# One tower layer on one core: order of the transposes in a late slot, of the first stores and loads, and of the last products

**Profile.** One profiled execution on the slowest core, in us unless ns is written; L12 is line 12 of the kernel. 1 busy time (PEld: TensorE's weight loads), 2 busy tenths in 40 slices (PEclk: granted clock), 3 DMA queues, 4 the chain that ended last, 5 costly groups with the idle time before them and its releaser, 6 DMA issues.

```text
span 439.3 us, 12462 instructions
## 1 busy us (share of the span) xinstructions
PE 407.6 (93%) x5040; PEld 373.3 (85%) x5040; DVE 264.2 (60%) x684; ACT 176.8 (40%) x360; POOL 91.7 (21%) x124
## 2 busy tenths in 40 slices
PE   7999987979998999899989998999999998979977
PEld 3998876969988899889988998999889998869876
DVE  1136567575758766685848574857486756782421
ACT  0113531433373336433653356233824373245332
POOL 3041532220212122210312131202221212221110
PEclk9999995868999999999999999999999999968999
DMA  7977645342443233431453154305432344310000
GB/s 248 388 211 235 199 108 131 86 118 74 107 100 93 62 70 99 106 87 35 108 117 79 40 126 101 96 23 127 94 85 54 81 102 99 78 32 1 26 1 25
DMA packets 43689, 44.49 MB, mean 101 GB/s; under 512 B 27008, under 2 KB 35728, under 8 KB 43632
## 3 DMA queue, kind: packets, MB, share of 16 engines
q1 hardware_dynamic: 42144, 42.72, 37.2%
q10 hardware_dynamic: 1456, 0.95, 0.8%
q0 software_dynamic: 32, 0.02, 0.1%
HBM read 20.11 MB, written 15.23 MB: 80 GB/s over the span
## 4 chain that ended last, share of the span: by engine, by line
PE 52%; issue 26%; DVE 7%; POOL 6%; DMA 3%; SPq 3%; ACT 2%; POOLq 0%; DVEq 0%; ACTq 0%
PE work_ps L890 10%; PE work_ps L848 9%; PE work_ps L736 8%; PE ot_ps L834 4%; PE work_ps L694 4%; PE pt_ps L816 3%; PE work_ps L750 3%; POOL arena_p L625 3%; PE work_ps L762 3%; PE s_ps L804 2%; POOL h_bo L601 2%; DVE arena_r L1142 2%; PE work_ps L760 2%; PE work_ps L876 2%; DMA arena_r<-in_pix 2%
## 5 line engine op out<-in xcount | busy, mean ns | idle before, releaser
L625 POOL TENSOR_TENSOR arena_p<-arena_p,precip 85x340 f32<-85x340 f32 x64 | 48.0, 750 | 243.4 <-DVE precip L1176 243.4
L967 ACT ACTIVATE arena_p<-shifted 85x340 f32<-85x340 f32 x64 | 30.4, 485 | 82.4 <-DVE shifted L1165 82.3
L1174 DVE TENSOR_REDUCE psums<-arena_p 85x4 f32<-85x340 f32 x64 | 31.4, 490 | 48.3 <-ACT arena_p L967 48.3
L1142 DVE TENSOR_TENSOR arena_r<-work_ps,rel_bias 106x508 f32<-106x508 f32 x64 | 40.8, 681 | 27.8 <-PE work_ps L762 23.4
L848 PE MATMUL work_ps<-w_o,arena_o 128*114 128x192 f32 (+1 forms) x288 | 52.1, 336 | 1.6 <-ACT arena_o L985 1.6
L976 ACT COPY arena_p<-pt_ps 85x340 f32<-85x340 f32 x64 | 27.9, 436 | 58.7 <-PE pt_ps L816 58.6
L890 PE MATMUL work_ps<-w_out,hid 128*114 128x192 f32 (+1 forms) x288 | 50.2, 328 | 0.6 <-ACT hid L998 0.6
L848 PEld LDWEIGHTS work_ps<-w_o,arena_o 128*114 128x114 f32 (+1 forms) x288 | 47.8, 183 | 2.1 <-issue 1.9
L890 PEld LDWEIGHTS work_ps<-w_out,hid 128*114 128x114 f32 (+1 forms) x288 | 46.0, 178 | 0.9 <-issue 0.8
L816 PE MATMUL pt_ps<-ident,arena_p 85*85 85x85 f32 x256 | 33.0, 253 | 8.6 <-POOL arena_p L625 7.1
L760 PE MATMUL work_ps<-p_sb,q_sb 64*64 64x127 f32 x512 | 36.2, 280 | 3.0 <-ACT q_sb L949 2.6
(11 more groups left out here) (117 smaller groups left out, 832.9 us busy)
## 6 DMA issues: line engine op xcount, KB each, us to landing
r_scratch<-arena_r SPq DMA_DIRECT2D x64, 127.0 KB
arena_r<-r_scratch SPq DMA_DIRECT2D x32, 212.5 KB
arena_v<-v_tiles SPq DMA_DIRECT2D x16, 240.0 KB
arena_v<-in_w SPq DMA_DIRECT2D x4, 576.0 KB, 10.7
arena_v<-v_tiles SPq DMA_DIRECT2D x16, 144.0 KB
arena_r<-in_pix SPq DMA_DIRECT2D x2, 768.0 KB, 7.6
r_scratch<-arena_r SPq DMA_DIRECT2D x32, 43.7 KB
out_h<-y_sb SPq DMA_DIRECT2D x16, 85.5 KB
```

Source lines behind the costliest of these rows:

```text
L625: nc.gpsimd.tensor_tensor(probn[:, buf], prob[:, buf], precip[:, buf].unsqueeze(2).to_broadcast([T, HH, T]), ALU.mult).then_inc(probn_done, 1)
L1142: nc.vector.tensor_tensor(raw_sb[0:LATE_AT + LATE_T, n % RAW_RING, :, half, :], ps[0:LATE_AT + LATE_T, 0:HH * RW].rearrange("p (h w) -> p ...
L1174: nc.vector.reduce_sum(psums[:, buf], prob[:, buf], AX.X).then_inc(sum_done, 1)
```

**Old kernel.**

- time, median of 3: 439.48 us
- the profiled execution's own time: 441.45 us
- its span in the profile: 439.3 us
- TensorE matmul busy (PE): 407.6 us, 93%
- VectorE busy (DVE): 264.2 us, 60%
- ScalarE busy (ACT): 176.8 us, 40%
- GpSimd busy (POOL): 91.7 us, 21%

**Computes.**

```python
def reference(x, cls_tok, W0, b0, W1, b1, W2, b2, Wq, Wk, Wv, Wrk, r_w_bias, r_r_bias, Wo, bo, in_weight, in_bias, out_weight):
    # x: 32 images of 64 x 64 x 3; patches of 8, 16 and 32 pixels give 64 + 16 + 4 tokens of 192 numbers
    h = tok(x, ...)                                            # patches @ W + b for each size, one after the other
    h = concatenate([cls_tok, h], axis=1)                      # 85 tokens in each image
    xn = layernorm(h)
    q, k, v = xn @ Wq * K ** -0.5, xn @ Wk, xn @ Wv            # 8 heads of 64, values of 96
    rel = relative_shift((q + r_r_bias) @ (pos_emb @ Wrk).T)   # row t of the product is shifted by t
    attn = softmax((q + r_w_bias) @ k.T + rel)
    h = h + (attn @ v) @ Wo + bo
    return h + gelu(layernorm(h) @ in_weight.T + in_bias) @ out_weight   # 768 hidden numbers
```

**Change tried.**

- In slot 6 of the iterations 1 to 6, TensorE's transposes of probabilities (and ScalarE's copy of them) come after the dense products of parts 0 and 1 instead of ahead of them.
- In the prologue TensorE makes the bands of images 0 and 1 ahead of the `v` products. SyncE's queue stores both bands, loads both, then moves the values of tiles 0 and 1, stores band 2, moves tile 2, loads band 2. The semaphore of stored bands is split in two, one for each buffer.
- The coarse pixels come in four loads instead of two, the first ahead of the token biases, and each middle tile waits for its own.
- In the last quad the second layer norm, `x2t` and `up` are no longer cut into two parts: `up` has 340 columns once. `down` of tile 1 of the quad before leaves slot 7 and stands after the last value products, `down` of tile 2 after the last `wo`. The last quad's `h1` lies in `xn`.
- In `qk` and `up` the product with `w_lo` comes second and the one with `x_lo` third, and the first waits for `x_hi` alone.

```diff
-    (7, 0): [("down", 1)],
 }
 LAST_WO = (7, 1)
-TAIL = [("down", NQ - 2, 2), ("wo", NQ - 1, 1), ("wo", NQ - 1, 2), ("x2t", NQ - 1, 0)]
+TAIL = [("wo", NQ - 1, 1), ("down", NQ - 2, 1), ("wo", NQ - 1, 2), ("down", NQ - 2, 2), ("x2t", NQ - 1, 0)]
 TAIL += [("up", NQ - 1, m) for m in range(MH)]
-TAIL += [("down", NQ - 1, 0), ("x2t", NQ - 1, 1)]
-TAIL += [("up", NQ - 1, MH + m) for m in range(MH)]
-TAIL += [("down", NQ - 1, 1), ("down", NQ - 1, 2)]
-TAIL_NORM2 = {("wo", NQ - 1, 1): (0, 1), ("wo", NQ - 1, 2): (2,), ("x2t", NQ - 1, 0): (3,)}
+TAIL += [("down", NQ - 1, j) for j in range(len(TILES))]
+TAIL_NORM2 = {("wo", NQ - 1, 1): (0, 1), ("wo", NQ - 1, 2): (2, 3)}
 GELU_AT = {q: 5 for q in range(1, NQ)}
 QUAD_OF = {"norm1": 2, "xt": 1, "qk": 1, "v": 1, "bias": 1, "wo": -1, "norm2": -1, "x2t": -1, "up": -1, "down": -1}
-PROLOGUE = ([("qk", 0, m) for m in range(2 * QM)] + [("rel", 0, 0)] + [("v", 0, j) for j in range(len(TILES))]
-            + [("xt", 1, 0), ("rel", 0, 1)])
+PROLOGUE = ([("qk", 0, m) for m in range(2 * QM)] + [("rel", 0, 0), ("rel", 0, 1)]
+            + [("v", 0, j) for j in range(len(TILES))] + [("xt", 1, 0)])
...
-    return slot % 2 == 0 and not edge(q)
+    return slot % 2 == 0 and not edge(q) and slot != GELU_AT[q] + 1
...
+        rows1 = [h1] * (NQ - 1) + [xn]
...
+            sp.dma_start(w_tok1, ins["w1"]).then_inc(ld["w1"], 16)
+            sp.dma_start(pix[:, 0], ins["pix"][:, 0]).then_inc(ld["pix0"], 16)
             sp.dma_start(b_tok[:, :, :], ins["b_tok"]).then_inc(ld["btok"], 16)
-            sp.dma_start(w_tok1, ins["w1"]).then_inc(ld["w1"], 16)
-            for part in range(2):
-                subs = slice(2 * part, 2 * part + 2)
-                sp.dma_start(pix[:, subs], ins["pix"][:, subs]).then_inc(ld[f"pix{part}"], 16)
+            for sub in range(1, SUB):
+                sp.dma_start(pix[:, sub], ins["pix"][:, sub]).then_inc(ld[f"pix{sub}"], 16)
...
-            def move_values(q, par):
-
-                wait(sp, ot_full, (q - 1) * G)
-                if q == 1:
-                    sp.wait_ge(w_split, 6)
+            def move_values(q, par, tiles):
+
+                if tiles[0] == 0:
+                    wait(sp, ot_full, (q - 1) * G)
+                    if q == 1:
+                        sp.wait_ge(w_split, 6)
...
+                    if j not in tiles:
+                        continue
...
-            def skew(q, img):
+            def store_band(q, img):
...
-                sp.wait_ge(raw_wr, RAW_LANDED * (n + 1))
+                                 raw[LATE_AT + a - EARLY_T:LATE_AT + b - EARLY_T]).then_inc(raw_wr[n % RAW_RING], 16)
+
+            def load_band(q, img):
+
+                n = q * G + img
+                sp.wait_ge(raw_wr[n % RAW_RING], RAW_LANDED * (n // RAW_RING + 1))
...
+            def skew(q, img):
+
+                store_band(q, img)
+                load_band(q, img)
...
-            skew(0, 0)
-            move_values(0, 0)
-            skew(0, 1)
+            store_band(0, 0)
+            store_band(0, 1)
+            load_band(0, 0)
+            load_band(0, 1)
+            move_values(0, 0, (0, 1))
+            store_band(0, 2)
+            move_values(0, 0, (2,))
+            load_band(0, 2)
+            skew(0, 3)
             for q in range(NQ):
-                skew(q, 2)
-                skew(q, 3)
+                if q > 0:
+                    skew(q, 2)
+                    skew(q, 3)
                 if q + 2 < NQ:
                     load_quad(q + 2, q % 2)
                 if q + 1 < NQ:
-                    move_values(q + 1, (q + 1) % 2)
+                    move_values(q + 1, (q + 1) % 2, range(len(TILES)))
                     skew(q + 1, 0)
...
-                passes_of = [(w_hi, x_hi), (w_hi, x_lo), (w_lo, x_hi), (w_bhi, x_b), (w_blo, x_b)]
+                passes_of = [(w_hi, x_hi), (w_lo, x_hi), (w_hi, x_lo), (w_bhi, x_b), (w_blo, x_b)]
                 for p, (w, x) in enumerate(passes_of):
-                    if i == 0 and p in (0, 3):
-                        evacuated(pe, "xt", q, 0, p // 3)
+                    if i == 0 and p == 0:
+                        pe.wait_ge(x_hi_done, 2 * q + 1)
+                    if i == 0 and p in (2, 3):
+                        evacuated(pe, "xt", q, 0, p - 2)
...
+            def x2t(q, par, _):
+                pe.wait_ge(ln2_step, (q + 1) * 9)
...
-                passes_of = [(w_hi, x2_hi), (w_hi, x2_lo), (w_lo, x2_hi), (w_bhi, x2_b), (w_blo, x2_b)]
+                passes_of = [(w_hi, x2_hi), (w_lo, x2_hi), (w_hi, x2_lo), (w_bhi, x2_b), (w_blo, x2_b)]
                 for i, (w, x) in enumerate(passes_of):
-                    if m == 0 and i in (0, 3):
-                        evacuated(pe, "x2t", q, part, i // 3)
-                    last = nc.tensor.matmul(bank[:, cols], w[:, c:c + 128], x[:, cols], start=(i == 0),
+                    if m == 0 and i == 0:
+                        pe.wait_ge(x2_hi_done, 2 * q + 1)
+                    if m == 0 and i in (2, 3):
+                        evacuated(pe, "x2t", q, 0, i - 2)
+                    last = nc.tensor.matmul(bank[:, 0:NT], w[:, c:c + 128], x[:, :], start=(i == 0),
                                             stop=(i == len(passes_of) - 1))
...
-                for kind, quad, n in TAIL[:2]:
+                for kind, quad, n in TAIL[:1]:
                     work[kind](quad, quad % 2, n)
                 probs_transpose(lagged(q, par, 1, LAG_PROBS))
                 weighted_values(lagged(q, par, 2, LAG_VALUES))
-                for kind, quad, n in TAIL[2:]:
+                for kind, quad, n in TAIL[1:]:
```

More of the change, by code:

```diff
@@ L113, in tile_parts @@
     return [(0, len(TILES))] if q < NQ - 1 else [(0, len(TILES) - 1), (len(TILES) - 1, len(TILES))]
-def columns(a, b):
-    return slice(TILES[a][0], TILES[b - 1][0] + TILES[b - 1][1])
 LAG_SUMS, LAG_PROBS, LAG_VALUES = 1, 2, 3
@@ L372, in build @@
         ld = {n: sem("ld_" + n) for n in (
-            "w0", "fine0", "fine", "late", "pix0", "pix1", "w1", "w20", "w21", "w22", "w23", "btok", "qk", "v", "rk", "rwb",
+            "w0", "fine0", "fine", "late", "pix0", "pix1", "pix2", "pix3", "w1", "w20", "w21", "w22", "w23", "btok", "qk", "v", "rk", "rwb",
             "o", "in", "bin", "out", "const")}
@@ L389, in build @@
         rel_bias_done = sem("rel_bias_done")
-        raw_wr = sem("raw_wr")
+        raw_wr = [sem(f"raw_wr{r}") for r in range(RAW_RING)]
         rel_ld = [sem(f"rel_ld{r}") for r in range(REL_RING)]
@@ L522, in skew @@
                 for a, b in R_WRITES[0]:
-                    sp.dma_start(r_early[n, a:b], raw[a:b]).then_inc(raw_wr, 16)
+                    sp.dma_start(r_early[n, a:b], raw[a:b]).then_inc(raw_wr[n % RAW_RING], 16)
                 for a, b in R_WRITES[1]:
                     sp.dma_start(r_late[n, a - EARLY_T:b - EARLY_T],
-                                 raw[LATE_AT + a - EARLY_T:LATE_AT + b - EARLY_T]).then_inc(raw_wr, 16)
-                sp.wait_ge(raw_wr, RAW_LANDED * (n + 1))
+                                 raw[LATE_AT + a - EARLY_T:LATE_AT + b - EARLY_T]).then_inc(raw_wr[n % RAW_RING], 16)
+            def load_band(q, img):
+                n = q * G + img
+                sp.wait_ge(raw_wr[n % RAW_RING], RAW_LANDED * (n // RAW_RING + 1))
                 for half in range(2):
@@ L675, in _ @@
                     pe.wait_ge(ld["w1"], 16)
-                    pe.wait_ge(ld["pix0"], 16)
-                if i == FIRST_MID + 2:
-                    pe.wait_ge(ld["pix1"], 16)
+                if kind == "mid":
+                    pe.wait_ge(ld[f"pix{t}"], 16)
                 if i == LARGE + 1:
@@ L850, in wo @@
                 last.then_inc(full, 1)
[L852 to L856, removed]
+            def x2t(q, par, _):
+                pe.wait_ge(ln2_step, (q + 1) * 9)
+                banks = [take("x2t", q, 0, k) for k in range(KC)]
                 for k, (row, rows) in enumerate(((0, KA), (KA, KB))):
                     bank, full = banks[k]
-                    for j in range(a, b):
-                        t0, tokens = TILES[j]
+                    for j, (t0, tokens) in enumerate(TILES):
                         last = nc.tensor.transpose(bank[0:rows, t0:t0 + tokens], x2[0:tokens, j, row:row + rows],
@@ L863, in x2t, with up @@
                     last.then_inc(full, 1)
-            def up(q, par, n):
-                part, m = divmod(n, MH)
-                cols = columns(*tile_parts(q)[part])
+            def up(q, par, m):
                 c = WIN + m * 128
-                bank, full = take("up", q, n)
+                bank, full = take("up", q, m)
                 if m == 0:
                     pe.wait_ge(w_split, 6)
-                passes_of = [(w_hi, x2_hi), (w_hi, x2_lo), (w_lo, x2_hi), (w_bhi, x2_b), (w_blo, x2_b)]
+                passes_of = [(w_hi, x2_hi), (w_lo, x2_hi), (w_hi, x2_lo), (w_bhi, x2_b), (w_blo, x2_b)]
                 for i, (w, x) in enumerate(passes_of):
-                    if m == 0 and i in (0, 3):
```

(34 more changed lines are left out.)

**After the run.**

| | before | after |
|---|---|---|
| time, median of 4 | 440.71 us (438.77 to 443.11) | 428.79 us (426.73 to 430.29) |
| profiled execution's own time | 441.45 us | 430.29 us |
| its span | 439.3 us | 428.4 us |

A forecast was written before the change was run, and what follows sets the result against it. TensorE, busy 93% of the span, was taken as the bound. Gains of 1.5 + 7.5 + 6 + 3 + 1 = 19 us off 439.5 gave about 421 us, 8 times in 10 between 412 and 430.

The forecast's parts named there:

- two middle terms: Gains in the first iteration, 7.5 us, and in slot 6 of six iterations, 6 us.
- both ends: Gains at the kernel's start, 1.5 us, and at its end, net 3 us.
- First iteration: Image 1's scores come late behind value moves; both bands first recovers TensorE idle and half-clock time: 7.5 us counted.
- The split into 3 us of idle time and 6 us from the clock: First iteration: some 3 us idle go, about 6 of 13 us at half clock come back; 9 us, counted as 7.5.
- Slot 6: In six iterations a ready `down` product of 2 us fills the transposes' 1.2 us wait for GpSimd: 6 us.
- Start: First middle tile waits for half the pixel load, biases no longer ahead: about 1.5 us, some perhaps taken back later.
- End: Last quad: uncut `up` saves 2.5 us, two held-back `down` tiles fill waits, about 1.3 us remains at the norm: net 3 us.
- Order of passes: In `qk` and `up`, starting earlier on `x_hi` alone gives 1 us.
- The feared case: Waits only move (slot 6's to slot 7, image 1's to image 2) and the end's clock drops: 441 us.
- Its other half: At the end, the uncovered norm halves the clock for the last 10 us of products, costing 5 us.

**Why the prediction was right in its two middle terms and wrong at both ends.**

The kernel became 11.9 us faster (440.71 to 428.79 us, ratio 0.9725). Two parts of the change made this, 6 us each: SyncE's queue stores and loads the first two bands ahead of the values, and in slot 6 dense products fill TensorE's wait for GpSimd. Both sit at places where TensorE stood still on something that had only been put in the wrong order. The forecast had 19 us and 421 us; the measured 428.79 us lies just inside its 412 to 430 because that range had room for terms that gave nothing, and not because every step held.

**First iteration: forecast 7.5 us, measured 6.2.** The prediction said that the queue of SyncE moved all values before it stored and loaded the band of image 1, so that TensorE stood still at 64 to 66 us. From the first scores to the input transposes of iteration 1 the kernel took 39.99 us before and 33.78 us after. The bands' order alone, put into the kernel before, gave 33.77 us and a time of 437.23 against 443.19 us (ratio 0.9877, 0.9812 to 0.9942); with the queue's order alone put back in the kernel after, the stretch was 38.4 us. So the order of the bands is the cause of this half of the gain, and the queue's order of 4.7 of the 6.2 us.

How the queue held TensorE was forecast only in part. The idle time at 64 to 66 us was not yet the late scores of image 1: TensorE waited 2.06 us for VectorE's copy of a later band, and that copy waited 2.57 us for the store of band 1, which was issued at 61.14 us behind 8.49 us of value transfers. The late scores made the next wait, 2.63 us up to 71.5 us, for a copy of ScalarE that stood behind their exponential. After the change the first wait is gone and the second is 1.91 us.

The split into 3 us of idle time and 6 us from the clock does not hold either. In the stretch TensorE's idle time fell by 1.4 us (7.4 to 6.0) and its busy time by 4.8 us (32.6 to 27.8), with 18.2 us at half clock before and 4.4 after. But the clock is not a cause that stands by itself. With the queue's order put back the clock was at half for only 6.8 us, TensorE then stood still for 9.0 us, and the stretch was 38.4 us long. And when two idle products ran ahead of the keys in the kernel after, the 3.4 us at half clock that it had near 69 us (a dip) did not come: the stretch stayed at 33.56 us, and the wait at its end, for VectorE's copy of a band, was 4.1 us instead of 2.7. The bands set the length of this stretch, and what the clock gave back was mostly waited away.

**Slot 6: forecast 6 us, measured 5.9.** The transposes waited 1.2 us for GpSimd in six iterations, because in slot 4 the exponentials are put off for the Gelu table. With the transposes behind the `down` products the wait is gone, and the period of an iteration falls from 46.0 to 45.06 us. With this line alone put back the period was 46.1 us and the wait again 7.1 us in six times. Of 7.1 us about 1.2 came back as a longer wait for VectorE's band ahead of the next input transposes (0.31 us before, 0.54 after, in five iterations).

**Start: forecast 1.5 us gained, measured 0.9 us lost. This step failed.** The prediction took the first middle tile of tokens to be held by the pixel load alone, and the time won there to arrive at the first scores. First, idle products that keep TensorE streaming ran until 10.5 us, so the tile started at 10.51 instead of 10.97 us. Second, the first quad's rows go out to DRAM and come back. In the kernel after their store was issued 0.7 us earlier (26.5 against 27.2 us), but their load no earlier (30.2 against 30.0 us), and the windowed keys, the next products, started at 36.62 instead of 36.45 us: VectorE's token additions that they wait for stand behind the statistics of these rows. Third, TensorE, done sooner, now stood still for 1.4 us instead of 0.5 ahead of the keys, and its clock was at half, 1.2 GHz, from 38.5 to 41.9 us, which the kernel before did not have. From the keys to the first scores it took 20.3 us, where two kernels with the same order of products there and without the dip took 18.6 and 18.7 us; the dip thus cost about 1.5 us, more than the whole 0.9 us that was lost. With the gap filled by idle products there was no dip in that stretch; that the gap causes it is likely and not proven, as the dip near 69 us was absent in that execution too, with the wait there unchanged. With the old loads back the time was 428.47 us (443.19 us for the kernel before on the same chip), no worse than with the new ones.

**End: forecast 3 us, measured 0.2 us lost. This step failed too.** The prediction let two held-back `down` tiles fill the waits for the value copy, but they do not stand in the wait that counts. In the old order `down` came ahead of the second `wo` product of the last quad; in the new one `wo` comes first, and the copy of outputs that it needs stands behind ScalarE's load of the Gelu table. That makes a new wait of 2.0 us, and after it the clock fell to half for 3.4 us, so that `wo` took 3.86 instead of 2.18 us. With that table load moved behind the copy the end took 46.9 us instead of 50.1: 3.2 us better, which puts it 2.9 us under the kernel before. So the 3 us were about right as a total, and a queue of ScalarE that the prediction hadn't followed took them back. One piece was sized too high: the uncut `up` took 5.6 us, waits included, and not 4.7, against 3.6 and 3.5 us for the two parts, so it saved 1.6 us and not 2.5. The Trainium skill, "ScalarE: Activation LUTs", section "What ACT_TABLE_LOAD costs", gives about 1283 ns for the load instruction; the trace agrees with 1.28 us, from 397.97 to 399.25 us. The same section adds a drain of about 1380 ns to every switch of tables; here ScalarE's next copy of outputs started at 399.37 us, 1.4 us after the load had begun, so no such drain shows.

**Order of passes: forecast 1 us, none found.** It was not tried by itself. But the kernel that had the new order and only slot 6 put back had a period of 46.1 us in the iterations, where the kernel before had 46.0. In the last iteration and the end TensorE's waits for the low part at `up` went from 3.4 us in three to 1.3 us in one, and two of the three belong to the cut `up`.

Sum by the trace: +0.9 - 6.2 - 5.9 + 0.2 = -11.0 us of span, where 19 were forecast; 2.4 us are missing at the start, 1.3 in the first iteration, 3.2 at the end, and the 1 us for the passes. The feared case, that the waits only move, happened in small (1.2 us in the iterations) and at the end, where it ate a whole term. Its other half, half clock over the last 10 us, did not come: from 404 us to the end the granted clock was 1.00.

**What to carry to other kernels.**

When one queue both moves bulk and starts round trips over DRAM, start the round trips first: here two bands ahead of the values, on the queue and on TensorE, gave 6 us of 443. When work is moved into a wait, follow every engine on the way to the product that now comes first: a table load of 1.28 us that had been hidden behind a filler product became a wait of 2.0 us and a dip of the clock as soon as the filler was moved behind. And work that ends sooner in front of a round trip through DRAM bought only a longer gap here (1.4 us instead of 0.5).

**What the runs showed of the hardware.**

TensorE's clock answered short gaps, and not always in the same way. Ahead of the keys of the first quad TensorE stood still for 0.5 us in the kernel before and in the kernel after with its old pixel loads, and no dip followed. With the bands' order alone put into the kernel before the gap was 0.6 us, and 3.4 us at half clock followed; so did 3.4 us behind 1.0 us (the queue's order put back) and 1.4 us (the kernel after), and 6.8 us behind 1.6 us (slot 6 put back) and 2.2 us (the table load moved). With the gap filled there was none. But the length of a gap does not decide it alone: near 69 us TensorE waited 1.91 us both in the kernel after and in the one with the filled gap, and the clock fell to half for 3.4 us in the first and not in the second.

The price of a dip depends on what stands behind it. The Trainium skill, "TensorE: Matmul & The Clock Gate", section "Terms", puts the penalty of a throttled stretch at its length times the share of the clock that is withheld, here a half. The 12 `wo` instructions agree: with 3.4 us at half clock they took 3.86 us, at full clock 1.95 to 2.18 us. So does the stretch from the keys to the first scores, in which TensorE hardly waits: 18.6 to 18.7 us without a dip, 20.2 to 20.3 us with 3.4 us at half clock, 21.6 to 21.7 us with 6.8 us. Where waits for other engines follow, it is an upper bound: in the first iteration the kernel before ran 18.2 us at half clock, the kernel after with the queue's order put back 6.8 us, and it was only 1.6 us shorter in that stretch (38.4 against 40.0 us), since both wait there for bands.

Part of the spread between executions is the clock. The four of the kernel after took 430.29, 429.15, 428.44 and 426.73 us, at mean granted clocks of 0.968, 0.972, 0.976 and 0.98. More clock alone did not make a faster kernel: with the gap ahead of the keys filled the four executions had 0.98 to 0.984 and took 426.82 to 429.17 us, no less than those (on another chip).
